# Splitting node rows on two engines group by group, far sums turned back earlier, and a node table in another order, in a graph network on one core

**Profiler page.** How to read it: one execution, slowest core, us unless ns; L and a number is a source line. 1 busy time by engine, 2 the same in 40 slices (tenths; PEclk the granted TensorE clock), 3 DMA queues, 4 the chain that set the end, 5 groups by cost and what they waited for, 6 DMA issues and landing times. The chain is left out here.

```text
span 5753.2 us, 126898 instructions
## 1 busy us (share of the span) xinstructions
PE 4571.3 (79%) x41923; PEld 3947.9 (69%) x41926; DVE 2966.1 (52%) x5201; ACT 1765.6 (31%) x2568; POOL 3327.2 (58%) x3497
## 2 busy tenths in 40 slices
PE   4641699655555359796969999999999999985995
PEld 2320599422222159696948999999999999975995
DVE  6854666777777321313135555555555555534335
ACT  0110000466667720000013333333333333322442
POOL 1004677777777777777007777777777777740000
PEclk9775699989989779698979999999999999987996
DMA  1344577233332379497934444444444444445883
GB/s 52 133 172 171 110 172 169 90 116 113 114 110 105 130 293 419 168 412 272 399 131 118 118 117 118 117 117 118 117 118 118 117 117 117 117 61 108 230 231 81
DMA packets 912337, 892.94 MB, mean 155 GB/s; under 512 B 326543, under 2 KB 814637, under 8 KB 905906
## 3 DMA queue, kind: packets, MB, share of 16 engines
q1 hardware_dynamic: 799776, 725.66, 38.4%
q0 software_dynamic: 112464, 166.06, 11.2%
HBM read 708.70 MB, written 182.60 MB: 155 GB/s over the span
## 5 line engine op out<-in xcount | busy, mean ns | idle before, releaser
L1941 POOL DMA_INDIRECT edge_mlp_b_rows<-b_table,edge_mlp_recs x1664 | 1585.6, 953 | 791.2 <-issue 425.6
L1129 POOL DMA_INDIRECT out_records<-nodes_scatter_recs,nodes_scatter_rows x1650 | 1641.7, 995 | 529.0 <-issue 489.2
L1407 PE MATMUL build_p_ring<-build_hot_near,build_hot_far 128*128 128x392 f16 x2400 | 522.4, 366 | 382.6 <-ACT build_p_ring L1430 198.5
L2064 DVE CAST edge_mlp_hot_t<-edge_mlp_p_turned 128x512 f32<-128x512 bf16 x416 | 287.7, 692 | 836.7 <-PE edge_mlp_p_turned L1987 836.7
L1407 PEld LDWEIGHTS build_p_ring<-build_hot_near,build_hot_far 128*128 128x128 bf16 x2400 | 247.0, 103 | 657.6 <-issue 554.2
L1995 PE MATMUL edge_mlp_p_pre<-edge_mlp_hot_t,edge_mlp_a_blk 128*128 128x128 f32 x3328 | 670.4, 283 | 10.1 <-DMA edge_mlp_b_rows<-b_table,edge_mlp_recs 8.0
L1996 PE MATMUL edge_mlp_p_pre<-c_ident,edge_mlp_b_rows 128*128 128x128 f32 x3328 | 646.0, 276 | 0.0
L1496 PE MATMUL sum_x_p_main<-sum_x_parts,sum_x_tiles 128*128 128x192 bf16 x5488 | 457.6, 247 | 165.4 <-DVE sum_x_parts L1439 165.4
L1964 PE MATMUL edge_mlp_p_m<-edge_mlp_w,edge_mlp_h 128*128 128x128 f32 x3328 | 576.3, 295 | 0.1
L1496 PEld LDWEIGHTS sum_x_p_main<-sum_x_parts,sum_x_tiles 128*128 128x128 f16 x5488 | 456.2, 98 | 166.7 <-issue 166.0
L1307 DVE TENSOR_TENSOR nodes_wide_sums<-nodes_wide_sums,edge_mlp_p_sum 128x128 f32 x1664 | 473.6, 285 | 182.4 <-PE edge_mlp_p_sum L1975 3.9
(11 more groups left out here) (470 smaller groups left out, 6397.8 us busy)
## 6 DMA issues: line engine op xcount, KB each, us to landing
sum_x_tiles<-edge_counts SPq DMA_DIRECT2D x168, 768.0 KB
edge_mlp_a_blk<-a_table SPq DMA_DIRECT2D x1664, 64.0 KB
edge_counts<-build_plane SPq DMA_DIRECT2D x28, 3136.0 KB, 9.6
sum_z_tiles<-edge_counts SPq DMA_DIRECT2D x49, 1792.0 KB
sum_y_tiles<-edge_counts SPq DMA_DIRECT2D x84, 768.0 KB
sums_attr<-in_edge_attr SPq DMA_DIRECT2D x100, 512.0 KB
sum_x_tiles<-edge_counts SPq DMA_DIRECT2D x56, 832.0 KB
out_records<-place_padding SPq DMA_DIRECT2D x104, 256.0 KB
```

The costliest lines, as they stand in the source:

```text
L1129: pool.indirect_dma_start(out=out_rec, out_offset=bass.IndirectOffsetOnAxis(ap=rows[s][:, c:c + 1], axis=0), in_=recs[s][:, c], in_offset= ...
L1407: pe.matmul(p_ring[:, ds(banks[c], 1), 0:KEYS], hot_far[s][:, c // 2, :, c % 2], hot_near[s][:, c // 2, :, c % 2], start=False, stop=True, ...
L1941: pool.indirect_dma_start(out=b_rows[s][:, c], out_offset=None, in_=b_tab, in_offset=bass.IndirectOffsetOnAxis(ap=recs[s][:, c, FE + 1:FE ...
```

**Starting point.**

| | us |
|---|---|
| median of 3 runs | 5745.83 (5741.8 to 5748.05) |
| the profiled execution | 5754.9 |
| its span in the profile | 5753.2 |

**Computes.**

```python
def gin_conv(x, W, b, src, dst):
    agg = jax.ops.segment_sum(x[src], dst, num_segments=N)
    return (x + agg) @ W + b
...
messages = x[src] + x[dst] + edge_attr
out = jax.ops.segment_sum(messages, dst, num_segments=x.shape[0])
...
msg = norm[:, None] * (xc @ W1.T + b1 + xr * xc @ W2.T + b2)
agg = jax.ops.segment_sum(msg, row, num_segments=n)
```

**Modification.**

`split_rows` is replaced by two functions: ScalarE makes the casts and VectorE the subtractions, in groups of 7 blocks, staggered so that each engine always has another group between two steps of one. In `in_pass` TensorE waits for the groups of a tile, in the first plane alone. The two lots of transposes move ahead of the last two rounds, which are written out behind the loop; VectorE adds the turned sums between its reduces, and the last five blocks after the last one. In `out_pass` TensorE waits for groups in the first row of blocks; ScalarE casts main and far rows ahead of its copies. The z table is ordered by lane and then by block, and x_node is computed to match in five more instructions.

```diff
+            step(dve.tensor_scalar(q_i[:], k["x_node"][:], 7, None, ALU.logical_shift_right))
+            step(dve.tensor_copy(qf[2][:], q_i[:]))
+            step(dve.tensor_scalar(q_i[:], k["x_node"][:], P - 1, None, ALU.bitwise_and))
+            step(dve.tensor_copy(q_no[:], q_i[:]))
+            step(dve.scalar_tensor_tensor(out=k["x_node"][:], in0=q_no[:], scalar=float(NB), in1=qf[2][:], op0=ALU.mult, op1=ALU.add))
...
-def split_rows(dve, step, parts, rows, rest):
-
-    step(dve.tensor_copy(parts[:, :, 0], rows))
-    step(dve.tensor_tensor(rest, rows, parts[:, :, 0], ALU.subtract))
-    step(dve.tensor_copy(parts[:, :, 1], rest))
-    step(dve.tensor_tensor(rest, rest, parts[:, :, 1], ALU.subtract))
-    step(dve.tensor_copy(parts[:, :, 2], rest))
+def cast_parts(act, made, taken, parts, rows, rest, groups):
+    for i in range(len(groups) + 2):
+        for t in range(3):
+            if 0 <= i - t < len(groups):
+                lo, hi = groups[i - t]
+                if t:
+                    act.wait_ge(taken[t - 1], i - t + 1)
+                act.copy(parts[:, lo:hi, t], (rest if t else rows)[:, lo:hi]).then_inc(made[t], 1)
+
+def take_parts(dve, made, taken, parts, rows, rest, groups):
+    for i in range(len(groups) + 1):
+        for t in range(2):
+            if 0 <= i - t < len(groups):
+                lo, hi = groups[i - t]
+                dve.wait_ge(made[t], i - t + 1)
+                dve.tensor_tensor(rest[:, lo:hi], (rest if t else rows)[:, lo:hi], parts[:, lo:hi, t], ALU.subtract).then_inc(taken[t], 1)
...
 def in_pass(nc, together, name, k, counts, sb_x, acc, acc_x):
...
+        @block.scalar
+        def _(act):
+            cast_parts(act, parts_cast, rest_made, parts, sb_x, acc, groups)
+
         @block.tensor
         def _(pe):
-            pe.wait_ge(chain, 5)
-            for n, j in in_order(pe):
+            def turn_back(lo, hi):
+                for b in range(lo, hi):
+                    mm = pe.transpose(p_back[:, b - lo], acc_x[:, b * P:(b + 1) * P], k["ident"][:])
+                mm.then_inc(turned, 1)
+
+            for n, j in in_order(pe, 2):
+                if isinstance(n, int) and n == rounds - 2:
+                    pe.wait_ge(x_added, XSLOTS)
+                    turn_back(0, wide)
+                if isinstance(n, int) and n == rounds - 1:
+                    pe.wait_ge(back_out, 2)
+                    turn_back(wide, HB)
                 for h in range(2):
                     wait_count(pe, main_out[h], n)
                     for u in range(SLOTS):
                         pe.wait_ge(loaded[h][u], n * 16 + 16)
+                        if isinstance(n, int) and n == 0 and h == 0:
+                            pe.wait_ge(parts_cast[2], -(-cuts[u + 1] // GROUP))
...
-            step = Chain(dve, chain)
-            split_rows(dve, step, parts[:], sb_x[:], acc[:, 0:NB])
+            take_parts(dve, parts_cast, rest_made, parts, sb_x, acc, groups)
...
+            with dve.Fori(add_rounds, rounds - early - 2) as i:
+                main(i + early, i)
+
+            def add_back(lo, hi, of, half):
+                dve.tensor_tensor(acc[:, lo:hi], acc[:, lo:hi], p_back[:, of:of + hi - lo, half * F:(half + 1) * F], ALU.add).then_inc(back_out, 1)
+
+            done = (rounds - early - 1) * 4
+            dve.wait_ge(turned, 1)
...
+            add_back(0, wide, 0, 0)
+            add_back(HB, HB + wide, 0, 1)
+            main(rounds - 2, rounds - early - 2)
+            dve.wait_ge(turned, 2)
...
+            add_back(wide, HB, 0, 0)
+            add_back(HB + wide, done, 0, 1)
+            main(rounds - 1, rounds - early - 1)
             for h in range(2):
                 dve.wait_ge(main_out[h], rounds)
...
+            add_back(done, NB, done - HB - wide, 1)
...
 def out_pass(nc, name, k, counts, acc, z_tab, width):
...
-            sp.dma_start(rows_by_block(z_tab), acc[:, 0:NB, 0:width]).then_inc(z_stored, 16)
+            sp.dma_start(z_tab.rearrange("(p b) f -> p b f", p=P), acc[:, 0:NB, 0:width]).then_inc(z_stored, 16)
...
-            pe.wait_ge(chain, 10)
...
                     pe.wait_ge(copied[g % 4], r * 2 + (g // 4 + 1))
+                    if isinstance(r, int) and r == 0:
+                        if g < len(groups):
+                            pe.wait_ge(parts_cast[2], g + 1)
+                        else:
+                            pe.wait_ge(far_cast[2], 1)
...
         @block.scalar
         def _(act):
+            cast_parts(act, parts_cast, rest_made, parts, acc[:, :, 0:width], rest, groups)
+            act.wait_ge(z_in, 16 * XB)
+            cast_parts(act, far_cast, far_left, parts[:, NB:BLOCKS], far, far_rest, [(0, XB)])
             for r, h, n in block_steps(act):
...
-            step = Chain(dve, chain)
-            split_rows(dve, step, parts[:, 0:NB], acc[:, 0:NB, 0:width], rest[:])
-            dve.wait_ge(z_in, 16 * XB)
-            split_rows(dve, step, parts[:, NB:BLOCKS], far[:], far_rest[:])
+            take_parts(dve, parts_cast, rest_made, parts, acc[:, :, 0:width], rest, groups)
+            take_parts(dve, far_cast, far_left, parts[:, NB:BLOCKS], far, far_rest, [(0, XB)])
```

More of the change, by code:

```diff
@@ L90 @@
 assert all(n * SIXTH >> 16 == n // RING for n in range(ALL_SLOTS)) and ALL_SLOTS * SIXTH < 1 << 24 and ALIKE * PLANE_SLOTS % RING == 0
+assert NB % GROUP == 0 and XB == GROUP and (PLANES - FIRST_X // 2 * 2) // 2 >= 1
 assert PLANES % 2 == 0 and XSLOTS > EXTRAS and ALL_SLOTS % PLANE_SLOTS == 0 and XSLOTS % 8 == 0 and KEYS <= 512
@@ L1458, in in_pass @@
         p_back = ps("p_back", [P, wide, 2 * F])
-        chain, acc_zero = sem("split"), sem("acc_zero")
+        acc_zero, parts_cast, rest_made = sem("acc_zero"), [sem(f"parts_cast{t}") for t in range(3)], [sem(f"rest_made{t}") for t in range(2)]
+        groups = [(lo, lo + GROUP) for lo in range(0, NB, GROUP)]
         loaded, used, main_out = [sems("loaded_a"), sems("loaded_b")], [sems("used_a"), sems("used_b")], sems("main_out")
@@ L1469, in in_pass, with in_order @@
         block = st.block()
-        def in_order(eng):
+        def in_order(eng, last=0):
             for n in range(early):
                 yield n, n + first_x // 2
-            for i in steps(eng, rounds - early):
+            for i in steps(eng, rounds - early - last):
                 yield i + early, i
+            for n in range(rounds - last, rounds):
+                yield n, n - early
         @block.sync
@@ L1543, in _ @@
                     dve.wait_ge(x_added, i * adds + (c + 1))
-            if rounds - early > add_rounds:
-                with dve.Fori(add_rounds, rounds - early) as i:
-                    main(i + early, i)
+            with dve.Fori(add_rounds, rounds - early - 2) as i:
[4 more added lines that the diff above has]
+            dve.wait_ge(turned, 1)
+            for h in range(2):
+                dve.wait_ge(main_out[h], rounds - 2)
+            add_back(0, wide, 0, 0)
+            add_back(HB, HB + wide, 0, 1)
+            main(rounds - 2, rounds - early - 2)
+            dve.wait_ge(turned, 2)
+            for h in range(2):
+                dve.wait_ge(main_out[h], rounds - 1)
+            add_back(wide, HB, 0, 0)
+            add_back(HB + wide, done, 0, 1)
+            main(rounds - 1, rounds - early - 1)
             for h in range(2):
                 dve.wait_ge(main_out[h], rounds)
-            for n, (lo, hi) in enumerate(((0, wide), (wide, HB))):
-                dve.wait_ge(turned, n + 1)
-                upper = min(hi, NB - HB)
-                dve.tensor_tensor(acc[:, lo:hi], acc[:, lo:hi], p_back[:, 0:hi - lo, 0:F], ALU.add).then_inc(back_out, 1)
-                dve.tensor_tensor(acc[:, HB + lo:HB + upper], acc[:, HB + lo:HB + upper], p_back[:, 0:upper - lo, F:2 * F],
-                                  ALU.add).then_inc(back_out, 1)
+            add_back(done, NB, done - HB - wide, 1)
 def out_pass(nc, name, k, counts, acc, z_tab, width):
@@ L1573, in out_pass @@
         p_main = [ps(f"p_main{h}", [P, 512]) for h in range(2)]
-        ident_set, chain, z_stored, z_in = sem("ident_set"), sem("split"), sem("z_stored"), k["dma_gather"]
+        ident_set, z_stored, z_in = sem("ident_set"), sem("z_stored"), k["dma_gather"]
+        parts_cast, rest_made = [sem(f"parts_cast{t}") for t in range(3)], [sem(f"rest_made{t}") for t in range(2)]
+        far_cast, far_left = [sem(f"far_cast{t}") for t in range(3)], [sem(f"far_left{t}") for t in range(2)]
+        groups = [(lo, lo + GROUP) for lo in range(0, NB, GROUP)]
         loaded, turns, copied, used, main_out = sems("loaded"), sems("turns"), sems("copied"), sems("used"), sems("main_out")
```

**Predicted.** Stages run in series; TensorE sets the pace mid-pass, the split at each pass's start. 3 x (10.6 + 3.0) + 9 = 49.8 us off the profiled 5754.9 gives 5705; with the median 9.1 lower, 5696 us, range 5685 to 5713.

**Effect.** The kernel now needs 0.69% less time.

The changed kernel takes **5705.05 us** (5700.98 to 5706.75, 4 runs) against 5745.24 before (4 runs): 40.2 us less, ratio 0.9931, 95% interval 0.9916 to 0.9945. The forecast was 5696, the range 5685 to 5713. The profiled execution of the changed kernel has a span of 5705.0 us.

What follows compares the result with a forecast made beforehand.

Steps and rivals of the forecast that it cites:

- What bounds it: Whole kernel: stages follow one another, each waiting for all of the one before, so time saved inside a pass reaches the end.
- The start: Start of the three passes: split shared by ScalarE and VectorE brings the first reduce at 17.1 us, not 27.7; 10.6 per pass.
- I take 0.6: Split at each pass's start: a ScalarE cast lasts 0.6 us, three per group make 1.8 us, so ScalarE paces.
- rival (b): Start of passes: waits between tiles keep TensorE at 1.2 GHz in the first plane; gain 5.7 per pass, 5711 us; chance 0.15.
- The end: End of the three passes: transposes and additions move between planes, 1.4 us stand where 7.2 stood, less 2.8 moved; 3.0 per pass.
- The z store: Z pass: lane order speeds the table's store of 260 B rows; between nothing and 13.4 us at the opening rate, taken 9.
- a gather still at 23: Z pass, sign of being wrong: GpSimd's first gather still 23 us behind the store, instead of near 5245 us.
- rival (a): Z store stays as slow, each 260 B row costing the same wherever its neighbour lies; 41 us less, 5705 us; chance 0.27.
- What was costed at nothing: Z pass's main split by groups, its far rows' chain, and the five renumbering instructions at the end of planning: no time each.
- The far rows' chain: Z pass: turned-tile copies queue behind the far rows' casts, five steps of 0.6 us as before; the wait stays the same.
- Rival (c): Mid-pass: TensorE loses its 6 us lead, waits at tiles and the clock drops; slower, 5835 us at one per plane; chance 0.04.
- Rival (d): Start of passes: ScalarE's casts come so late that the first plane ends where it did; 9 us less, 5737; chance 0.04.

**Why the prediction was right or wrong.**

**What bounds it: right.** A pass got shorter by what its start and its end lost.

**The start: right mechanism, under-sized.** Taken 10.6 us per pass; the first reduces came 13.0, 11.2 and 12.0 earlier, and undoing the part costs 11.6. The term that was mis-sized is ScalarE's pace: "I take 0.6", 1.8 us a group; casts begin 0.47 apart and a group takes 1.40, so the last cast ended 10.6 us after the start, not 13.5. TensorE therefore never waited for a group once it had begun, and the wait that rival (b) lived on didn't arise: a start at 4.8 and the 10.35 us of a first plane before make 15.2, the first reduces came at 14.6 to 16.0. The working named this case itself (casts at 0.5 us: a gain of 12). The clock was sized about right: by the windows it rose some 3.1, 5.9 and 5.6 us after the first matmul in the three passes, where the working had 4.6. The lines of the second and third pass, whose first matmuls are at 2378.05 and 2644.54:

```profile
2382.00:2384.00 2.00, 2.00 (x15) 1.89 (x13) 1.14 (x3) 1.60 (x4) 1.59 (x2) 0.52 1.01 419
2650.00:2652.00 2.00, 2.00 (x25) 1.99 (x24) 1.66 (x1) 0.32 (x1) 1.69 (x2) 0.96 1.02 411
```

The first tile, taken as there after 3 to 4 us, was no earlier than the second group: it ended the wait in the first pass, and in five passes of the experiments TensorE began only with it, 5.2 to 6.7 us after the start.

**The end: right.** Taken 3.0 between 2.0 and 3.5; 5.7 us saved, two times 1.3 paid; undoing it costs 2.8 as it stands and 3.0 without the clock's share.

**The z store: the step that failed.** "The fall after 0.41 MB looks like something full behind the engines, which drains better in order, so I lean to the fast end: 9 us." The fall is there, but order doesn't cure it: 3.2 us were lost instead of 9 gained, the first gather came 26.2 us behind the store (a gather still at 23 was one of the prediction's own signs of being wrong), and block order measures 3 to 5 us faster, a loss that the range of this term (nothing to 13.4) excluded without a reason. The bound itself was of the right kind: 8.3 us for 256-byte rows. What it needs is another row length, which the change doesn't bring. So rival (a), 5705, is what happened, but that its number is met to 0.1 us is luck: a slower store (2.9 us) and better passes (45.0 for 40.8) cancel within what a median tells. The forecast is off by 9 us, as much as its term for the store. Why lane order is the slower one for 260-byte rows stays open.

**What was costed at nothing: right as far as seen.** The z pass's main split in groups gave nothing, and its first reduce moved by 2.9 us with a store that moved by 3.2. The far rows' chain was as long as before, but not out of reach: by another order on ScalarE it gives 7.9 us. The five renumbering instructions cost nothing, as taken: VectorE's wait behind them is 3.49 us instead of 4.39, and its next instruction comes 0.53 us later (651.28 against 650.75), as does the last one ahead of them.

**Rival (c)** had TensorE wait for tiles in mid-pass. After the first tile no wait for one shows in the passes (planes at 8.0 to 8.2 us, but for those with the far sums or the transposes). **Rival (d)** fell with the first matmul at 4.85 us.

**What to carry to other kernels.**

Where an engine waits for a whole table to be prepared, groups pay once another engine shares the preparation: here groups alone, with VectorE's steps one behind the other, gave 2 us and ScalarE 10. When a store of many rows drops from its opening rate, look at the row's length in bytes before its order: 28 or 60 bytes of padding per row (288, 320) took 15 us off a 26 us store. A serial chain of small casts ahead of an engine's main loop is worth a look at what queues behind it.

**What the runs showed of the hardware.**

- 260-byte rows from SBUF are stored at some 220 GB/s for the first 1.5 to 2 us and then at some 80 by lane or 100 by block, with stretches of 50 to 60; rows of 256, 288, 320 and 512 bytes hold 217 to 350 throughout.
- One register operation for each wait on a loaded number lengthened the count stage by 55 us, and reading the same numbers as 16-bit halves, with no instruction more, by some 20 to 23. Neither was expected to cost that; where it sits wasn't followed up.
- After the far sums of a pass the next reduce comes 11.06 or 12.71 us behind the last (11.44 in two passes), and which of the two differs between passes and executions: 12.71 in 6 of the 42 passes profiled, with either split. In the changed kernel it was 12.71 in the first pass (before: the second), with a granted clock of 0.50 in between:

```profile
2108.00:2110.00 2.00, 2.00 (x15) 1.90 (x14) 0.00 (x0) 0.00 (x0) 1.50 (x2) 0.50 1.01 417
```

- Profiled spans differ by 48.2 us, more than the medians' 40.2. At least part of that lies in the node network ahead of the z pass, which the change doesn't touch: the same 252 matmuls took 72.5 us at a mean granted clock of 0.81 before and 64.7 us at 0.92 after (windows, before and then after). Over the 14 profiles here this stage goes from 61.5 us at 0.97 to 73.4 at 0.80, in no order that follows the edits, so profiles of single executions can differ there by as much as one part of this change is worth.

```profile
5145.10:5217.60 72.50, 62.13 (x252) 40.09 (x252) 29.56 (x60) 20.23 (x22) 0.00 (x0) 0.81 0.00 1
```

```profile
5101.40:5166.10 64.70, 54.54 (x252) 33.22 (x252) 29.55 (x60) 20.23 (x22) 0.00 (x0) 0.92 0.00 1
```
